# Inverse norms in seven VectorE operations instead of eight, and another order of the calls on four engines

## The chip, the cores and the metric

The kernel runs as one program on the 8 cores of one Trainium2 chip. Each core takes one sequence of the batch (256 tokens, 128 channels); the cores exchange nothing. The time is device microseconds of the slowest core, the median of repeated executions. All times below are microseconds (us) unless they are marked ns.

## The reference

The output is `x + attention(xn) + layers(xn)` with `xn` the normalised input. The first attention is small. Nearly all of the work is `layers`: six times an attention layer (16 heads of 64, windows of 32 tokens that also see the window before) and a gated feed-forward layer.

```python
def attn_layer(x, Wqkv, qs, ksc, Wo):
    q, k, v = (sh(t) for t in jnp.split(x @ Wqkv, 3, -1))
    q = l2norm(q) * qs
    k = l2norm(k) * ksc
    q = q * cos * scale + rotate_half(q) * sin * scale
    k = k * cos * inv + rotate_half(k) * sin * inv
    out = local_attention(q, k, v)
    return out @ Wo

def ffn_layer(x, g, bln, W1, b1, W2, b2):
    xn = (x - mu) / jnp.sqrt(var + 1e-05) * g + bln
    a, gate = jnp.split(xn @ W1 + b1, 2, -1)
    return a * jax.nn.gelu(gate, approximate=False) @ W2 + b2

def l2norm(t):
    return t / jnp.maximum(jnp.linalg.norm(t, axis=-1, keepdims=True), 1e-12)

for i in range(DEPTH):
    x = attn_layer(shift_tokens(x), ...) + x
    x = ffn_layer(shift_tokens(x), ...) + x
```

The change is in `l2norm`: one over the root of the sum of squares of each head of each token.

## The kernel before

Everything is float32. A **unit** `u` is one layer for one tile of 128 tokens: 6 layers x 2 tiles are 12 units, 0 to 11. A unit's heads are worked in two **chunks** `h` of 8 heads (512 columns). All five engines run programs that are written out by hand: a call such as `turn_keys(s, 0)` puts the instructions of one step of one unit and chunk into that engine's queue, with the semaphores that it waits for. An engine works through its queue strictly in order, so the order of the calls sets who waits behind whom. In the steady part each engine's program is a loop over `s`, in which the attention of unit s-1, the feed-forward layer of unit s-1 and the projections of unit s are interleaved. Below, **a** is the unit in attention and feed-forward, **b** = a+1 the unit that is being projected.

The steps of a unit, by engine:

- TensorE (PE). `project` makes keys, queries and values from `x_attn` (one product of 512 columns, two instructions in the trace). `turn_keys`, `turn_queries`, `turn_probs` and `turn_mixed` are four transposes each, into `turn_bank[0]` (keys, queries) or `turn_bank[1]` (probabilities, mixed values). Each of them waits until ScalarE has copied the one before out of the same bank. `mask` starts the bank of scores, `score` and `mix` are 16 small products each, `project_out` is the output projection, `centre` and `variance` are the statistics of the normalisation, `widen_gates`, `widen_values` and `narrow` are the feed-forward products. `spread_root` spreads the inverse deviation over all rows. `keep_busy` is a filler product on which nothing waits.
- VectorE (DVE). `rotate_cos`, `rotate_sin` (keys), `sum_squares`, `inverse_norms`, `peaks`, `below_peak`, `denominators`, `reciprocals`, `normalise`, `add_attention`, `scale_channels`, `variance_eps`, `spread_out`, `scale_gates`, `scale_values`, `gated`, `add_ffn`.
- ScalarE (ACT). `copy_queries`, `square`, the copies `value_out`, `key_out`, `query_out`, `probs_out` and `mixed_out` out of the PSUM banks, `numerators` (Exp), `square_centred`, `gelu`, and `load_table`, which loads the table of Gelu or of Exp.
- GpSimd (POOL). `rotate_queries`, `add_keys`, `add_queries`, `norm_keys` and `norm_queries` (rotated value times inverse norm), `layer_tables`, and `inverse_root(u)`, the inverse deviation from `veps`.
- SyncE (SP) issues the loads of weights and the copies of the values `vn` into `v2`. The change does not touch its order.

`inverse_norms(u, h, steps)` issues the named steps of a chunk's inverse norms. Each step waits for the one before by a semaphore. The input is `ssum[:, h]`, 16 numbers per partition (8 heads of keys and 8 of queries), the output `rnorm[:, h]`. Before the change there are eight steps: step 0 floors the sum (L869), step 1 makes a first guess from the bits of the number (L816), step 2 multiplies (L818), and steps 3 to 7 (L820 to L827) are `scalar_tensor_tensor` operations of two tensors. All of them read and write SBUF tiles of 16 columns.

## Time and profile before

| | |
|---|---|
| median of 3 runs | 273.56 us (273.19 to 275.26) |
| profiled execution, its own time | 273.13 us |
| its span on the slowest core (7) | 271.2 us (270.1 to 271.2 over the cores) |
| granted TensorE clock | 1.0 of full speed on every core |
| TensorE busy | 253.7 us, 94% of the span |
| VectorE, ScalarE, GpSimd busy | 231.4, 192.5 and 162.9 us |

The span is the time from the first to the last instruction; 1.9 us lie around it. A busy TensorE in this table includes the tail of each product that the next one overlaps. The rest of the trace is read by start times: within one engine, the distance from one start to the next is what an operation costs its successor.

### The profile page before, as it was taken

What the parts mean: (1) busy time and instruction counts of PE and PEld (TensorE: products, weight loads), DVE (VectorE), ACT (ScalarE), POOL (GpSimd) and SP (SyncE); (2) the same over time, 40 slices, a digit from 0 to 9 for tenths busy, and PEclk for the clock granted to TensorE, in tenths of its full rate; (3) what the DMA queues carried; (4) which work ended last, traced back from release to release, by engine and by line L of the source; (5) the groups of instructions that cost most, each with busy time, mean ns of one, the idle gap of its engine ahead of it and who ended that gap; (6) DMA issues with size and microseconds to landing.
All of it is one profiled execution on the core that took longest, in us unless ns stands there. A gap on an engine that the chain in (4) does not pass through costs nothing.

```text
span 271.2 us, 7671 instructions; the slowest of 8 cores (270.1 to 271.2 us)
## 1 busy us (share of the span) xinstructions
PE 253.7 (94%) x2646; PEld 176.7 (65%) x2646; DVE 231.4 (85%) x585; ACT 192.5 (71%) x354; POOL 162.9 (60%) x182
## 2 busy tenths in 40 slices
PE   8979899998999999999999999999999999998785
PEld 8735676576676577576667667567567567566564
DVE  5798988998998998998998998998998998897624
ACT  6758578588588588588578578678678677678532
POOL 6779393586386387387387377378378377457000
PEclk9999999999999999999999999999999999999999
DMA  6944625805624714723824634823733712303200
GB/s 151 281 147 109 163 84 127 193 17 126 148 80 98 191 49 112 172 69 86 180 73 99 162 92 93 167 75 79 174 101 82 201 56 69 89 4 74 66 10 12
DMA packets 18039, 29.58 MB, mean 109 GB/s; under 512 B 3024, under 2 KB 5328, under 8 KB 18000
## 3 DMA queue, kind: packets, MB, share of 16 engines
q1 hardware_dynamic: 17712, 28.95, 43.1%
q8 instruction: 22, 0.36, 0.5%
q10 hardware_dynamic: 288, 0.13, 0.2%
q14 instruction: 17, 0.14, 0.2%
HBM read 17.14 MB, written 0.13 MB: 64 GB/s over the span
## 4 chain that ended last, share of the span: by engine, by line
PE 58%; DVE 12%; issue 6%; ACT 5%; POOL 3%; ACTq 0%; DVEq 0%; POOLq 0%
PE proj L1324 21%; PE turn L1310 12%; PE mix L1403 8%; PE ffn L1425 7%; PE score L1371 4%; PE score L1358 2%; ACT gate L636 2%; DVE gate L951 2%; POOL rcos L436 1%; DVE hT L977 1%; POOL qkr L443 1%; DVE root L816 1%; DVE peak L879 1%; PE stats L1434 1%; ACT L630 1%
## 5 line engine op out<-in xcount | busy, mean ns | idle before, releaser
L1324 PE MATMUL proj<-wqkv,x_attn 128*128 128x512 f32 x144 | 76.7, 617 | 2.0 <-ACT sq L560 0.5
L436 POOL TENSOR_TENSOR rcos<-rcos,rsin 128x512 f32<-128x512 f32 x24 | 30.5, 1272 | 27.6 <-DVE rsin L857 21.3
L452 POOL TENSOR_TENSOR rsin<-q_raw,tables 128x512 f32<-128x512 f32 x24 | 30.5, 1271 | 22.3 <-ACT q_raw L567 22.3
L459 POOL TENSOR_TENSOR rcos<-rcos,rsin 128x512 f32<-128x512 f32 x24 | 30.5, 1272 | 14.3 <-DVE root_h L820 11.3
L560 ACT ACTIVATE sq<-proj 128x512 f32<-128x512 f32 x48 | 28.2, 599 | 11.4 <-PE proj L1324 6.8
L848 DVE TENSOR_TENSOR rcos<-proj,tables 128x512 f32<-128x512 f32 x48 | 33.0, 688 | 3.6 <-ACT sq L560 2.1
L1310 PE MATMUL turn<-ident,qkr 128*128 128x128 f32 x192 | 30.1, 280 | 2.1 <-POOL qkr L443 0.9
L834 DVE TENSOR_REDUCE ssum<-sq 128x16 f32<-128x1024 f32 x24 | 29.2, 1217 | 3.0 <-ACT sq L560 2.7
L466 POOL TENSOR_TENSOR qkr<-rcos,rnorm 128x512 f32<-128x512 f32 x24 | 25.0, 1043 | 10.5 <-issue 8.4
L1403 PEld LDWEIGHTS mix<-v,pT 128*32 128x32 f32 x768 | 19.8, 109 | 17.5 <-ACT pT L610 10.3
L443 POOL TENSOR_TENSOR qkr<-rcos,rnorm 128x512 f32<-128x512 f32 x24 | 25.0, 1042 | 10.1 <-issue 7.4
L590 ACT ACTIVATE k<-turn 64x512 f32<-64x512 f32 x48 | 28.1, 586 | 3.6 <-PE turn L1310 2.9
L1324 PEld LDWEIGHTS proj<-wqkv,x_attn 128*128 128x128 f32 x144 | 21.8, 189 | 12.4 <-issue 8.9
L630 ACT ACT_TABLE_LOAD x23 | 29.5, 1283 | 0.4
L619 ACT ACTIVATE oT<-turn 128x512 f32<-128x512 f32 x24 | 14.3, 596 | 21.5 <-PE turn L1310 21.4
L1310 PEld LDWEIGHTS turn<-ident,qkr 128*128 128x128 f32 x192 | 21.3, 141 | 12.2 <-issue 5.3
L1403 PE MATMUL mix<-v,pT 128*32 128x128 f32 x768 | 25.9, 275 | 1.5 <-DMA v<-vn 0.8
L1371 PE MATMUL score<-k,qT 128*32 128x128 f32 x768 | 25.9, 275 | 0.9 <-ACT k L590 0.5
L1425 PE MATMUL ffn<-oT,wo 128*128 128x128 f32 x192 | 25.2, 282 | 0.7 <-ACT oT L619 0.7
L1425 PEld LDWEIGHTS ffn<-oT,wo 128*128 128x128 f32 x192 | 23.3, 191 | 2.3 <-ACT oT L619 1.6
L1371 PEld LDWEIGHTS score<-k,qT 128*32 128x32 f32 x768 | 19.8, 109 | 6.2 <-issue 4.0
L892 DVE TENSOR_REDUCE den<-probs 128x8 f32<-128x512 f32 x24 | 16.3, 680 | 6.1 <-ACT probs L604 6.1
(118 smaller groups left out, 482.9 us busy)
## 6 DMA issues: line engine op xcount, KB each, us to landing
wqkv<-in_Wqkv_dram SPq DMA_DIRECT2D x36, 256.0 KB, 5.2
v<-vn SPq DMA_DIRECT2D x72, 128.0 KB, 2.4
wo<-in_Wo_dram SPq DMA_DIRECT2D x12, 256.0 KB, 5.2
v<-vn SPq DMA_DIRECT2D x36, 64.0 KB, 2.0
w<-in_W_dram SPq DMA_DIRECT2D x6, 342.0 KB, 5.7
w<-in_W_dram SPq DMA_DIRECT2D x6, 192.0 KB, 6.0
rotary<-in_rotary_dram SPq DMA_DIRECT2D x2, 160.0 KB, 6.5
rotary<-in_rotary_dram SPq DMA_DIRECT2D x2, 128.0 KB, 4.8
```

What stands on the lines that cost most here:

```text
L436: nc.gpsimd.tensor_tensor(rcos[:, h, K], rcos[:, h, K], rsin[:, h, K], ALU.add).then_inc(k_added[h], 1)
L452: nc.gpsimd.tensor_tensor(halves(rsin[:, h, Q]), halves(q_raw[:, h])[:, :, ::-1, :], rotary_table(u, Q, 1), ALU.mult).then_inc(q_rotated_s ...
L459: nc.gpsimd.tensor_tensor(rcos[:, h, Q], rcos[:, h, Q], rsin[:, h, Q], ALU.add).then_inc(q_added[h], 1)
L560: nc.scalar.activation(sq[:, h, i], proj_bank[i][:, :], ACT.Square).then_inc(squared[i][h], 1)
L630: nc.scalar.activation(unused[:, column:column + 1], minus_half[:, 0:1], function).then_inc(table_loads, 1)
L834: nc.vector.tensor_reduce(ssum[:, h], sq[:, h].rearrange("p i (h d) -> p (i h) d", d=DIM_HEAD), AX.X, ALU.add).then_inc(summed[h], 1)
L848: nc.vector.tensor_tensor(halves(rcos[:, h, i]), halves(proj_bank[i][:, :]), rotary_table(u, i, 0), ALU.mult).then_inc(rotated_cos[i][h], 1)
L1310: return nc.tensor.transpose(out, in_, ident[:, :])
L1324: nc.tensor.matmul(proj_bank[h if i == V else i][:, :], x_attn[:, tokens(u)], wqkv[:, layer(u) % 2, h, i], start=True, stop=True).then_inc ...
L1371: last = nc.tensor.matmul(score_bank[rows, p * P:(p + 1) * P], qT[:, h, p, rows], window_keys(t, w, h, p), start=False, stop=True, skip_gr ...
L1403: last = nc.tensor.matmul(mix_bank[rows, p * P:(p + 1) * P], pT[:, h, p, rows], v2[:, t * TWIN + w, :, h, p * DIM_HEAD:(p + 1) * DIM_HEAD] ...
L1425: last = nc.tensor.matmul(ffn_bank[:, 0:P], wo[:, layer(u), h, p], oT[:, h, p], start=(h == 0 and p == 0), stop=(h == 1 and p == PAIRS - 1))
```

## The change

First, the inverse norms take seven steps. The tile `root` has eight planes of 16 columns per chunk and takes the place of four tiles. Steps 0, 1, 3 and 5 are `tensor_scalar` operations whose input is one plane read three times (a broadcast of 3 x 16) and whose output is three planes at once, written as one run of 48 columns. Steps 2, 4 and 6 multiply three planes with each other, as a `tensor_reduce` with the operation mult. The polynomials have other coefficients.

Second, the calls on TensorE, VectorE, ScalarE and GpSimd stand in another order, in the first units, in the loops and in the last units. The loops now take in unit 1 and unit 10.

Third, in several functions the waits of one instruction stand in another order among themselves.

```diff
-ROOT_STEPS = 8
+ROOT_STEPS = 7
+ROOT_PLANES = 8
...
-        floored = sb("floored", [P, 2, 2 * CHEADS])
-        root = sb("root", [P, 2, 2 * CHEADS])
-        root_h = sb("root_h", [P, 2, 2 * CHEADS])
-        root_p = sb("root_p", [P, 2, 2 * CHEADS])
+        root = sb("root", [P, 2, ROOT_PLANES, 2 * CHEADS])
...
-            def root_step_of(k, x, y, h, p, out):
+            def three(plane):
+                return plane.rearrange("p (o d) -> p o d", o=1).broadcast_to([P, 3, 2 * CHEADS])
+
+            def root_step_of(k, h):
+                planes = root[:, h]
+                def flat(first):
+                    return planes[:, first:first + 3].rearrange("p k d -> p (k d)")
+                def product(first, last, step, out):
+                    return nc.vector.tensor_reduce(out, planes[:, first:last + 1:step].rearrange("p k d -> p d k"), AX.X, ALU.mult)
+                if k == 0:
+                    return nc.vector.tensor_scalar(flat(0), three(ssum[:, h]), NORM_FLOOR, None, ALU.max)
                 if k == 1:
-                    return nc.vector.tensor_scalar(y.bitcast(I32), x.bitcast(I32), -0.5, GUESS, ALU.mult, ALU.add)
+                    return nc.vector.tensor_scalar(flat(1).bitcast(I32), three(planes[:, 0]).bitcast(I32), -0.5, GUESS,
+                                                   ALU.mult, ALU.add)
                 if k == 2:
-                    return nc.vector.tensor_tensor(h, x, y, ALU.mult)
+                    return product(0, 2, 1, planes[:, 4])
                 if k == 3:
-                    return nc.vector.scalar_tensor_tensor(h, h, ROOT_GAIN, y, ALU.mult, ALU.mult)
+                    return nc.vector.tensor_scalar(flat(5), three(planes[:, 4]), ROOT_LIN, ROOT_ONE, ALU.mult, ALU.add)
...
+                if k == 5:
+                    return nc.vector.tensor_scalar(flat(0), three(planes[:, 7]), LAST_LIN, LAST_ONE, ALU.mult, ALU.add)
+                return product(1, 5, 2, rnorm[:, h])
...
@@ the last products of the program on TensorE
             project_out(11, 1)
-            keep_busy(1, 2 * P, turn_bank[0])
             centre(11)
-            keep_busy(1, 2 * P, turn_bank[0])
             variance(11)
-            keep_busy(1, HALF, turn_bank[0])
             widen_gates(11)
             spread_root(11)
-            keep_busy(1, 2 * P, turn_bank[0])
             widen_values(11)
```

**TensorE, from the feed-forward products of unit a to the score of its second chunk.** `ident,qkr` is a turn of keys or queries, `ident,probs` a turn of probabilities, `windows16` the mask, `proj0<-wqkv` a projection into the bank of the keys, `proj1` into that of the queries; the values of chunk 0 or 1 go into the bank of that number. Before:

```order
L1458 MATMUL stats<-xnT,w1 114x129 x3
L1310 MATMUL turn0<-ident,qkr 128x128 x4
L1448 MATMUL mix<-ident,rstd 128x128
L1458 MATMUL ffn<-xnT,w1 114x129 x3
L1371 MATMUL score<-k2,qT 32x128 x16
L1310 MATMUL turn0<-ident,qkr 128x128 x4
L1474 MATMUL stats<-hT,w2 128x128 x3
L1310 MATMUL turn0<-ident,qkr 128x128 x4
L1358 MATMUL score<-windows16,ident16 128x512
L1324 MATMUL proj0<-wqkv,x_attn 128x512
L1310 MATMUL turn1<-ident,probs 128x128 x4
```

After, from the second projection of the values on:

```order
L1205 MATMUL proj1<-wqkv,x_attn 128x512
L1345 MATMUL stats<-xnT,w1 114x129 x3
L1335 MATMUL mix<-ident,rstd 128x128
L1191 MATMUL turn0<-ident,qkr 128x128 x4
L1345 MATMUL ffn<-xnT,w1 114x129 x3
L1255 MATMUL score<-k2,qT 32x128 x16
L1191 MATMUL turn0<-ident,qkr 128x128 x4
L1361 MATMUL stats<-hT,w2 128x128 x3
L1239 MATMUL score<-windows16,ident16 128x512
L1191 MATMUL turn0<-ident,qkr 128x128 x4
L1191 MATMUL turn1<-ident,probs 128x128 x4
L1205 MATMUL proj0<-wqkv,x_attn 128x512
```

The second projection of the values now stands between the variance and the gates' products. `spread_root` (`mix<-ident,rstd`) stands ahead of the turn of the queries. The mask of the second chunk stands ahead of the keys' turn, and the turn of the first chunk's probabilities ahead of the projection of the keys.

**VectorE, the inverse norms of unit b's second chunk and what follows them.** `veps<-mix` is `variance_eps`, `spread<-mix` is `spread_out`. Before (the floor stands ahead of the first of these rows):

```order
L869 TENSOR_SCALAR floored<-ssum 128x16
L923 TENSOR_SCALAR xnT<-stats,vectors 128x128
L929 TENSOR_SCALAR veps<-mix 128x1
L816 TENSOR_SCALAR root<-floored 128x16
L818 TENSOR_TENSOR root_h<-floored,root 128x16
L820 SCALAR_TENSOR_TENSOR root_h<-root_h,root 128x16
L822 SCALAR_TENSOR_TENSOR root_p<-root_h 128x16
L824 SCALAR_TENSOR_TENSOR root_h<-root_h,root_p 128x16
L826 SCALAR_TENSOR_TENSOR root_p<-root_p,root_h 128x16
L827 SCALAR_TENSOR_TENSOR rnorm<-root_p,root 128x16
L943 COPY spread<-mix 128x128
L951 TENSOR_TENSOR gate<-stats,spread 114x384
```

After:

```order
L773 TENSOR_REDUCE ssum<-sq 128x16
L859 TENSOR_SCALAR xnT<-stats,vectors 128x128
L865 TENSOR_SCALAR veps<-mix 128x1
L754 TENSOR_SCALAR root<-ssum 128x48
L756 TENSOR_SCALAR root<-root 128x48
L751 TENSOR_REDUCE root<-root 128x16
L761 TENSOR_SCALAR root<-root 128x48
L751 TENSOR_REDUCE root<-root 128x16
L765 TENSOR_SCALAR root<-root 128x48
L751 TENSOR_REDUCE rnorm<-root 128x16
L904 TENSOR_TENSOR b1<-stats,vectors 114x3
L879 COPY spread<-mix 128x128
```

The row `b1<-stats` stands there in the first unit of a layer alone. The floor moved behind `veps`, and the seven new steps stand where seven of the eight old ones stood. In the first chunk of the loop (not shown) the rotation of the queries, `rotate_cos(b, 0, Q)`, moved ahead of `denominators(a, 1)`, and the six steps 1 to 6 stand singly between larger operations. On ScalarE `load_table(a, Exp)` moved ahead of `query_out(b, 1)`, and in the second chunk `square(b, 1, Q)` moved ahead of `mixed_out(a, 1)`, `copy_queries(b, 1)` behind it.

**GpSimd, one turn of the loop.** L452 is `rotate_queries`, L459 `add_queries`, L443 `norm_keys`, L466 `norm_queries`, L472 `inverse_root`, L436 `add_keys` (L450, L457, L441, L464, L470 and L434 after). Before:

```order
L459 TENSOR_TENSOR rcos<-rcos,rsin 128x512
L443 TENSOR_TENSOR qkr<-rcos,rnorm 128x512
L452 TENSOR_TENSOR rsin<-q_raw,tables 128x512
L459 TENSOR_TENSOR rcos<-rcos,rsin 128x512
L466 TENSOR_TENSOR qkr<-rcos,rnorm 128x512
L472 TENSOR_TENSOR rstd<-veps,minus_half 128x1
L466 TENSOR_TENSOR qkr<-rcos,rnorm 128x512
L436 TENSOR_TENSOR rcos<-rcos,rsin 128x512
L443 TENSOR_TENSOR qkr<-rcos,rnorm 128x512
L421 TENSOR_TENSOR tables<-rotary 128x128
```

After:

```order
L457 TENSOR_TENSOR rcos<-rcos,rsin 128x512
L441 TENSOR_TENSOR qkr<-rcos,rnorm 128x512
L450 TENSOR_TENSOR rsin<-q_raw,tables 128x512
L464 TENSOR_TENSOR qkr<-rcos,rnorm 128x512
L470 TENSOR_TENSOR rstd<-veps,minus_half 128x1
L457 TENSOR_TENSOR rcos<-rcos,rsin 128x512
L434 TENSOR_TENSOR rcos<-rcos,rsin 128x512
L464 TENSOR_TENSOR qkr<-rcos,rnorm 128x512
L441 TENSOR_TENSOR qkr<-rcos,rnorm 128x512
L434 TENSOR_TENSOR rcos<-rcos,rsin 128x512
```

`norm_queries(b, 0)` and `inverse_root(a)` now come straight behind the second rotation of the queries. The two additions of the second chunk come behind `inverse_root`, ahead of both norms of that chunk.

## Rows read from the trace of the kernel before

**Rows 1.** The timeline, VectorE's `variance_eps` of three units: start us, us, engine, line, operation

```profile
39.52 0.16 DVE L929 TENSOR_SCALAR veps<-mix 128x1 f32<-128x1 f32 x1 [0.26 <-PE mix L1442]
...
142.21 0.16 DVE L929 TENSOR_SCALAR veps<-mix 128x1 f32<-128x1 f32 x1
...
162.72 0.16 DVE L929 TENSOR_SCALAR veps<-mix 128x1 f32<-128x1 f32 x1
```

**Rows 2.** The timeline, VectorE and GpSimd in the steady part (units 5 and 6)

```profile
139.03 1.27 POOL L452 TENSOR_TENSOR rsin<-q_raw,tables 128x512 f32<-128x512 f32 x1
...
140.13 1.22 DVE L834 TENSOR_REDUCE ssum<-sq 128x16 f32<-128x1024 f32 x1
...
141.66 1.05 POOL L466 TENSOR_TENSOR qkr<-rcos,rnorm 128x512 f32<-128x512 f32 x1
...
142.29 0.45 DVE L816 TENSOR_SCALAR root<-floored 128x16 int32<-128x16 int32 x1
...
142.78 0.18 DVE L818 TENSOR_TENSOR root_h<-floored,root 128x16 f32<-128x16 f32 x1
```

**Rows 3.** The timeline, TensorE from `turn_keys(a, 1)` to the first projection of values

```profile
147.57 0.66 PE L1310 MATMUL turn<-ident,qkr 128*128 128x128 f32 x4
...
148.28 1.10 PE L1324 MATMUL proj<-wqkv,x_attn 128*128 128x512 f32 x2
...
153.26 0.66 PE L1310 MATMUL turn<-ident,probs 128*128 128x128 f32 x4
...
154.74 1.08 PE L1403 MATMUL mix<-v,pT 128*32 128x128 f32 x32
...
155.75 0.66 PE L1310 MATMUL turn<-ident,on 128*128 128x128 f32 x4
...
156.53 1.10 PE L1324 MATMUL proj<-wqkv,x_attn 128*128 128x512 f32 x2
...
157.46 0.60 PE L1310 MATMUL turn<-ident,on 128*128 128x128 f32 x4
...
157.90 2.06 PE L1425 MATMUL ffn<-oT,wo 128*128 128x128 f32 x16
...
159.95 1.10 PE L1324 MATMUL proj<-wqkv,x_attn 128*128 128x512 f32 x2
```

**Rows 4.** The timeline, VectorE and ScalarE behind that projection of keys

```profile
149.43 0.69 DVE L848 TENSOR_TENSOR rcos<-proj,tables 128x512 f32<-128x512 f32 x1
...
150.04 0.68 DVE L857 TENSOR_TENSOR rsin<-proj,tables 128x512 f32<-128x512 f32 x1
...
151.06 0.69 DVE L879 TENSOR_REDUCE peak<-score 128x8 f32<-128x512 f32 x1 [0.23 <-PE score L1371]
...
151.79 0.69 DVE L886 TENSOR_TENSOR probs<-score,peak 128x512 f32<-128x512 f32 x1
...
152.59 0.62 ACT L604 ACTIVATE probs<-probs 128x512 f32<-128x512 f32 x1
```

**Rows 5.** The timeline, the feed-forward products and ScalarE, ahead of rows 3

```profile
142.18 0.91 PE L1458 MATMUL stats<-xnT,w 128*114 128x128 f32 x6
...
143.36 0.39 PE L1448 MATMUL mix<-ident,rstd 128*128 128x128 f32 x2
...
144.90 0.99 ACT L636 ACTIVATE gate<-gate,b 114x128 f32<-114x128 f32 x3 [0.25 <-DVE gate L951]
...
146.66 1.28 ACT L630 ACT_TABLE_LOAD   x1
```

**Rows 6.** The timeline of the first 30 us

```profile
19.00 0.97 DVE L824 SCALAR_TENSOR_TENSOR root_h<-root_h,root_p 128x16 f32<-128x16 f32 x1
...
29.01 1.08 PE L1403 MATMUL mix<-v,pT 128*32 128x128 f32 x32 [0.78 <-DMA v<-vn]
```

**Rows 7.** The timeline of the last unit, GpSimd and TensorE

```profile
264.08 0.55 POOL L472 TENSOR_TENSOR rstd<-veps,minus_half 128x1 f32<-128x1 f32 x1 [14.43 <-DVE veps L929]
...
265.27 0.39 PE L1448 MATMUL mix<-ident,rstd 128*128 128x128 f32 x2
```

More of the change, by code:

```diff
@@ L1276, in _ @@
             scale_gates(10)
+            peaks(11, 0)
+            below_peak(11, 0)
             scale_values(10)
@@ L1279, in _ @@
             gated(10, 0)
[L1280 to L1284 removed]
             peaks(11, 1)
             below_peak(11, 1)
+            denominators(11, 0)
             reciprocals(11, 0)
+            gated(10, 1)
+            normalise(11, 0)
+            gated(10, 2)
             denominators(11, 1)
[L1289 to L1290 removed]
             reciprocals(11, 1)
             normalise(11, 1)
+            add_ffn(10)
             add_attention(11)
@@ L1638, in _ @@
[L1638 to L1653 removed]
+            mix(10, 0)
```

535 lines of the change are left out of this document (171 added, 364 removed).

## The prediction

> **What bounds the kernel now.** I read the table first: TensorE is busy 94% of the span, VectorE 85%. Then I read one operation that comes once in each unit, `variance_eps`. It starts at 39.52 in unit 0, at 142.21 in unit 5 and at 162.72 in unit 6 [rows 1]: 20.54 and 20.51 us to the unit. Ten such periods are three quarters of the time, so a tenth of a us in the period is 1 us at the end. Then I read the starts on TensorE through one period [rows 3]. From the keys' turn of the second chunk (147.57) to `veps` (162.72) are 15.15 us, in which TensorE is nearly the whole chain. Small waits remain: the turn at 155.75 is followed by a projection at 156.53, 0.78 later, where a turn ahead of other work costs 0.44 (157.46 to 157.90) to about 0.50; that projection waits until VectorE has rotated the queries. From `veps` (142.21) to the keys' turn (147.57) are 5.36 us, and there TensorE isn't the bound. The chain goes over GpSimd's `rstd`, the spread, the gates, Gelu, the table load and, beside it, over the inverse norms and GpSimd's four passes for the second chunk.
>
> What the new steps are for shows in rows 2. GpSimd works on the queries' norm from 141.66 to 142.71. VectorE's step 1, 16 columns, starts at 142.29 and takes 0.45 us, to 142.74; the step behind it takes 0.18. So a small step that meets a pass of GpSimd ends when that pass ends. The reduction at 140.13 started while GpSimd's pass from 139.03 was running and took its usual 1.22. In the first units the same thing is dearer: step 5 takes 0.97 [rows 6].
>
> **The change part by part.** I write K for the start of the keys' turn of the second chunk, V for the start of `veps`, and walk the new order with the distances of the rows.
>
> (1) The seven steps by themselves. A step of 16 columns that depends on the one before costs 0.21 from start to start (0.18 [rows 2] and 0.03 to hand over). A wider step has 32 more columns; by the sum of squares and the peaks (1024 columns 1.22, 512 columns 0.69 [rows 2, 4]) a column costs 0.001, so 0.03 more: 7 x 0.24 = 1.68 against 8 x 0.21 = 1.68. By itself that is nothing. Bounds: 0.21 to 0.35 a step, the upper one if the strided reads of three planes or the broadcast are slow. What can go is the stall behind GpSimd: 0.28 a unit at step 1 (0.45 less 0.17).
>
> (2) From V to the next K. Before, the spread went out at 143.36 and Gelu began at 144.90 [rows 5], 1.54 later, of which some 0.1 was the norms' last step on VectorE. Now the second projection of the values (0.93, as 156.53 to 157.46) stands between variance and gates. The gates' products then begin at about V+0.80, the spread some 0.75 later (their 0.91 less the overlap), Gelu 1.45 after that: V+3.0. GpSimd has `rstd` ready long before, since its queue now reaches it while idle. The norm steps behind `veps` end at V+0.16+1.68 = V+1.84; the spread's copy can't come before V+1.98. So they are hidden, with 0.14 of slack. Gelu takes 0.99, the table load and what belongs to it 1.40 (146.66 to the Exp's place in the queue), and only then comes the copy of the queries, 0.6, and 0.12 to TensorE. The keys' turn needs that copy, since both turns use one bank: K = V + 3.0 + 1.0 + 1.4 + 0.72 = V+6.1, against V+5.36 before. GpSimd's side is not later: `rstd` 0.55, two passes of 1.27 and two of 1.05 behind V+0.2 end near V+5.5. The mask of the second chunk now stands ahead of the keys' turn; it waits for `below_peak`, which I find within 0.1 of the same time.
>
> (3) From K to V. The keys' turn and the turn of probabilities now come ahead of the projection of the keys: K+1.00. From there as in rows 3 and 4: 1.15 to the first rotation (148.28 to 149.43), 0.61 for each rotation, 0.73 for the peaks (151.06 to 151.79), 0.80 to Exp, 0.67 to the next turn (152.59 to 153.26). That is K+5.57; before it was 5.69. Then 1.48 to the second mix, 1.01 to the turn, and 0.50 to the projection: the 0.28 of waiting is gone, as the rotation of the queries now comes ahead of `denominators`. Then 0.93 and 0.44, 2.05 for the output projection, and 0.15 for two ties on ScalarE, where the squares now stand ahead of `mixed_out(a, 1)` and of the values' projection. Here K+12.13. The rest was 2.77 (159.95 to 162.72); it loses a projection (0.93) and gains a mask (0.25): 2.1. V = K+14.2.
>
> The new period is 6.1 + 14.2 = 20.3 by the bare sum, against 20.51. The walk meets five ties of under 0.15 us, and a second pass over them gave 20.57. I take 20.45: 9 x 0.06 = 0.5 us gained from unit 0 to unit 9, with bounds of 20.2 and 20.8.
>
> (4) The first units. The steps of chunk 0 no longer stall, three fillers move, and the tail of the norms isn't between them and the keys' turn. With the same distances the copy of the values of the second chunk ends at 19.9 in place of 21.5, and the mix, which waits for the values' transfer (29.01 [rows 6]), comes about as much earlier. The queries' copy of the second chunk takes 0.35 of it back in the chain of scores. I take `veps` of unit 0 at 37.8 in place of 39.52: 1.7 us. Bounds: 0.5 to 2.
>
> (5) The last units. In unit 10 the first mixed turn ahead of the second mix costs 0.2. In unit 11 the keys' copy no longer waits behind the Exp table load, so turns and mixes come 0.45 earlier. Fillers held the gates and with them the spread, which went at 265.27; `rstd` was ready at 264.63 [rows 7], so without it the spread can go at 264.67, 0.6 earlier. The fillers now stand behind the last real product and run beside the output transfer. Together -0.85. Whether the clock holds without them no row of the old order shows; it was 1.0 throughout, and gaps of TensorE there stay under 1 us.
>
> (6) Waits in another order cost or give at most some hundredths each; I take nothing, and leave 0.05 a unit in the bounds.
>
> Sum: 1.7 + 0.5 + 0.85 = 3.05 us off the profiled 273.13, so 270.1. The median is 0.4 above the profiled execution: 270.5.
>
> **A rule weighed.** Rows 2 show the stalls; they don't show a `tensor_scalar` of the new form. The Trainium skill, page "SBUF — State Buffer", section "Who interferes with whom", says that a VectorE instruction with two SBUF inputs, or one that runs in a two-port mode, takes turns with GpSimd, whole instruction against whole instruction, and that `tensor_reduce` never does; by that rule the stalls of rows 2 are the port. The page "VectorE: DVE Perf Modes", section "What auto-detection actually checks", lets a one-source operation into the two-port mode only if the outermost counts of source and destination are both even or equal. Here they are 3 and 48, so by it all seven steps are free of the stall; the sum above stays as it is.
>
> **The rivals.**
>
> (A) The new `tensor_scalar` steps stall as L816 did. For it: L816 and the new steps are the same kind of operation. Against: the other shape. GpSimd now runs two passes of 1.27 just while the second chunk's steps are in VectorE's queue (before, it stood idle there), so steps 1, 3 and 5 would each wait for the end of a pass. `rnorm` and the spread's copy behind it would come about 1.8 us later in each unit: 10 x 1.8 = +18, some 288 us. It decides as soon as one such step takes over 0.5.
>
> (B) Slower, by dearer steps. The chain of seven has 0.14 us of slack before the spread's copy. At 0.24 a step it is hidden; from 0.26 a step it sets the gates, Gelu, the table load and K. At 0.33 a step it is 2.3 us, 0.5 over the slack, on ten units +5 against the forecast: 275.5, and 0.35 a step gives 277. Speaks for it: strided reads, never seen in this trace. Against: the reciprocal and all small steps take under 0.2.
>
> (C) The ties fall the wrong way: the turn of probabilities ahead of the projection of keys makes VectorE start later than I have it, or the mask holds the keys' turn. 0.25 a unit: 273.2, no change.
>
> (D) TensorE closes up more. Its bare distances add to 19.3 a unit; if half of the waits that I put into K+5.57 and V+6.1 don't arise, the period is 20.1: -3.5, 267.
>
> **How the numbers follow.** The forecast (own range 269 to 272.3) has 0.40, (C) 0.22, (D) 0.18, (B) 0.13, (A) 0.04, and 0.03 for a gain beyond (D). The range runs from 266.3 to 276.6: it leaves out (A), the upper end of (B), and the last case. A measurement of this kernel tells about 1%, 2.7 us, from no change. Faster by over 1% is below 270.8: just over half of the forecast, (D) and the last case, 0.45. Slower by over 1% is above 276.3: (A), half of (B) and a little of (C), 0.15. The rest is 0.40.
>
> **What would show it.** In the changed profile: `veps` of unit 0 near 37.8; its distance from unit to unit 20.3 to 20.6; no small step of the norms over 0.3 us, with GpSimd working beside it; Gelu at V+3.0; the keys' turn at V+6.1 right behind the copy of the queries; the projection of the queries of chunk 1 0.5 behind the turn ahead of it; the last spread right behind `rstd`. The prediction is wrong if a step of the norms takes more than 0.26, or if the period comes out over 20.8 or under 20.2 from a wait that the walk doesn't have.

## The result, and the profile after

The changed kernel takes 262.96 us (median of 4 runs, 262.14 to 264.19); the kernel before takes 273.66 beside it (4 runs, 273.19 to 275.26). The ratio is 0.961, with a 95% interval of 0.957 to 0.965: 10.7 us faster, against 3 us forecast, and below the low end of the range, 266.3. The profiled execution took 262.14 us with a span of 260.3. In some executions of the experiments below, cores of a die ran at a granted clock of 0.89; they are left out, except for the order alone and the three by sixteen, in which every execution had cores below full clock.

The table of the page of the changed kernel: busy time, share of the span, instructions.

```profile
PE 243.9 (94%) x2646; PEld 174.0 (67%) x2646; DVE 219.9 (84%) x561; ACT 192.2 (74%) x354; POOL 162.4 (62%) x182
```

TensorE's share didn't move: it has the same 2646 instructions in a span that is 10.9 us shorter, and its busy time fell along with the span, from 253.7 to 243.9. So busy time, as the page counts it, isn't the work alone. The timeline, `veps` of units 0, 5, 6 and 11, answers to [rows 1]:

```profile
37.08 0.15 DVE L865 TENSOR_SCALAR veps<-mix 128x1 f32<-128x1 f32 x1
...
135.90 0.15 DVE L865 TENSOR_SCALAR veps<-mix 128x1 f32<-128x1 f32 x1
...
155.52 0.15 DVE L865 TENSOR_SCALAR veps<-mix 128x1 f32<-128x1 f32 x1
...
253.70 0.16 DVE L865 TENSOR_SCALAR veps<-mix 128x1 f32<-128x1 f32 x1
```

Unit 0 begins 2.4 us earlier than in [rows 1] (1.7 forecast). From unit 5 to 6 are 19.62 us, where 20.51 were before and 20.45 were forecast; below, "the period" is the mean distance of `veps` from unit 3 to unit 9: 19.68 here, 20.48 before. Behind the last `veps` are 6.6 us of span, against 7.35 before (271.2 less 263.85).

The same view, VectorE and GpSimd behind `veps` of unit 5, answers to [rows 2]:

```profile
135.97 0.19 DVE L754 TENSOR_SCALAR root<-ssum 128x48 f32<-128x48 f32 x1
136.13 0.55 POOL L470 TENSOR_TENSOR rstd<-veps,minus_half 128x1 f32<-128x1 f32 x1 [0.29 <-DVE veps L865]
136.65 1.27 POOL L457 TENSOR_TENSOR rcos<-rcos,rsin 128x512 f32<-128x512 f32 x1
136.67 0.20 DVE L761 TENSOR_SCALAR root<-root 128x48 f32<-128x48 f32 x1
136.91 0.21 DVE L751 TENSOR_REDUCE root<-root 128x16 f32<-128x48 f32 x1
137.15 0.20 DVE L765 TENSOR_SCALAR root<-root 128x48 f32<-128x48 f32 x1
137.39 0.21 DVE L751 TENSOR_REDUCE rnorm<-root 128x16 f32<-128x48 f32 x1
137.55 0.29 DVE L879 COPY spread<-mix 128x128 f32<-128x128 f32 x1
```

Steps 3 to 6 (the last four rows of the norms, from 136.67 on) all start while GpSimd's pass from 136.65 to 137.92 is running, and none takes over 0.21. The stall of [rows 2] is gone, though GpSimd now works exactly there. From the first step to the spread's copy are 1.58 us.

TensorE through one period answers to [rows 3]:

```profile
141.65 0.62 PE L1191 MATMUL turn<-ident,qkr 128*128 128x128 f32 x4
...
142.57 1.02 PE L1205 MATMUL proj<-wqkv,x_attn 128*128 128x512 f32 x2
...
146.96 0.65 PE L1191 MATMUL turn<-ident,probs 128*128 128x128 f32 x4 [0.25 <-ACT probs L578]
...
149.42 0.66 PE L1191 MATMUL turn<-ident,on 128*128 128x128 f32 x4
149.91 1.02 PE L1205 MATMUL proj<-wqkv,x_attn 128*128 128x512 f32 x2
...
151.32 2.01 PE L1312 MATMUL ffn<-oT,wo 128*128 128x128 f32 x16
153.16 1.11 PE L1205 MATMUL proj<-wqkv,x_attn 128*128 128x512 f32 x2
...
155.15 1.10 PE L1205 MATMUL proj<-wqkv,x_attn 128*128 128x512 f32 x2
```

The turn at 149.42 is followed by the projection of the queries 0.49 later, in place of 0.78: it waits no more. The output projection at 151.32 gives way to the projection of the values after 1.84, in place of 2.05. VectorE's first rotation answers to [rows 4]:

```profile
143.63 0.69 DVE L796 TENSOR_TENSOR rsin<-proj,tables 128x512 f32<-128x512 f32 x1 [0.63 <-PE proj L1205]
```

And the stretch behind `veps` of unit 6 answers to [rows 5]:

```profile
156.09 0.82 PE L1345 MATMUL stats<-xnT,w 128*114 128x129 f32 x6
...
156.75 0.39 PE L1335 MATMUL mix<-ident,rstd 128*128 128x128 f32 x2
...
158.12 0.99 ACT L610 ACTIVATE gate<-gate,b 114x128 f32<-114x128 f32 x3
...
159.12 1.28 ACT L604 ACT_TABLE_LOAD   x1
...
160.53 0.59 ACT L573 ACTIVATE qT<-turn 128x512 f32<-128x512 f32 x1
```

In the first units [rows 6] the mix that waited for the values' transfer until 29.01 now starts at 26.88 and waits for nothing, and in the last unit [rows 7] the spread follows right behind `rstd`:

```profile
26.88 1.08 PE L1290 MATMUL mix<-v,pT 128*32 128x128 f32 x32
...
253.94 0.55 POOL L470 TENSOR_TENSOR rstd<-veps,minus_half 128x1 f32<-128x1 f32 x1 [15.79 <-DVE veps L865]
254.54 0.49 PE L1335 MATMUL mix<-ident,rstd 128*128 128x128 f32 x2
```

### The profile page after: what moved, and what is told of

It is laid out like the page before. It is cut to its first block and busy times, and to the rows that moved or that the text cites. A ratio compares the mean times of both kernels' runs of the same rounds, so it can differ in the third digit from the quotient of the medians.

```text
span 260.3 us, 7647 instructions; the slowest of 8 cores (259.3 to 260.3 us)
## 1 busy us (share of the span) xinstructions
PE 243.9 (94%) x2646; PEld 174.0 (67%) x2646; DVE 219.9 (84%) x561; ACT 192.2 (74%) x354; POOL 162.4 (62%) x182
## 5 line engine op out<-in xcount | busy, mean ns | idle before, releaser
L434 POOL TENSOR_TENSOR rcos<-rcos,rsin 128x512 f32<-128x512 f32 x24 | 30.6, 1277 | 42.2 <-DVE rcos L787 36.6
L441 POOL TENSOR_TENSOR qkr<-rcos,rnorm 128x512 f32<-128x512 f32 x24 | 25.0, 1043 | 17.2 <-DVE rnorm L751 17.2
L450 POOL TENSOR_TENSOR rsin<-q_raw,tables 128x512 f32<-128x512 f32 x24 | 30.5, 1270 | 7.6 <-ACT q_raw L541 7.5
L457 POOL TENSOR_TENSOR rcos<-rcos,rsin 128x512 f32<-128x512 f32 x24 | 30.5, 1272 | 3.7 <-DVE rcos L787 3.5
L1191 PEld LDWEIGHTS turn<-ident,qkr 128*128 128x128 f32 x192 | 22.0, 141 | 12.4 <-POOL qkr L464 8.4
L464 POOL TENSOR_TENSOR qkr<-rcos,rnorm 128x512 f32<-128x512 f32 x24 | 25.2, 1049 | 0.0
L1312 PE MATMUL ffn<-oT,wo 128*128 128x128 f32 x192 | 24.4, 279 | 0.0
L796 DVE TENSOR_TENSOR rsin<-proj,tables 128x512 f32<-128x512 f32 x24 | 16.4, 685 | 6.3 <-PE proj L1205 6.3
```

The costliest lines, as they stand in the source:

```text
L434: nc.gpsimd.tensor_tensor(rcos[:, h, K], rcos[:, h, K], rsin[:, h, K], ALU.add).then_inc(k_added[h], 1)
L450: nc.gpsimd.tensor_tensor(halves(rsin[:, h, Q]), halves(q_raw[:, h])[:, :, ::-1, :], rotary_table(u, Q, 1), ALU.mult).then_inc(q_rotated_s ...
L457: nc.gpsimd.tensor_tensor(rcos[:, h, Q], rcos[:, h, Q], rsin[:, h, Q], ALU.add).then_inc(q_added[h], 1)
L1191: return nc.tensor.transpose(out, in_, ident[:, :])
L1312: last = nc.tensor.matmul(ffn_bank[:, 0:P], wo[:, layer(u), h, p], oT[:, h, p], start=(h == 0 and p == 0), stop=(h == 1 and p == PAIRS - 1))
```

## The experiments

Every kernel ran beside the kernel before on its chip; ratios are to that kernel, with the 95% interval where enough runs gave one. The column "period" is worked out as above, from the starts of `veps` of units 3 and 9 on one core; for the order alone and the three by sixteen it holds units at different clocks.

| kernel | time, us | ratio | period, us |
|---|---|---|---|
| before | 273.66 | 1 | 20.48 |
| changed | 262.96 | 0.961 (0.957 to 0.965) | 19.68 |
| changed again | 263.69 | 0.963 (0.954 to 0.972) | 19.68 |
| steps alone | 272.8 | 0.998 (0.994 to 1.003) | 20.42 |
| order alone | 309.6 | 1.130 (1.123 to 1.136) | 23.8 |
| three by sixteen | 297.7 | 1.086 (1.076 to 1.097) | 22.6 |
| steps and GpSimd | 285.0 | 1.038 (1.030 to 1.046) | 21.67 |
| old waits | 263.3 | none | 19.8 |
| GpSimd old | 269.4 | 0.979 (0.975 to 0.983) | 20.41 |
| values first | 268.4 | none | 20.32 |
| TensorE old | 269.8 | 0.985 (0.978 to 0.993) | 20.35 |
| VectorE old | 266.5 | 0.972 (0.967 to 0.978) | 20.08 |
| rotation late | 264.7 | none | 19.89 |
| projection first | 263.8 | 0.961 (0.952 to 0.970) | 19.86 |
| squares late | 263.8 | 0.959 (0.954 to 0.965) | 19.68 |
| old tail | 265.1 | 0.965 (0.956 to 0.974) | 19.68 |
| copy before load | 278.1 | 1.011 (1.004 to 1.019) | 21.13 |
| queries first | 274.1 | 0.998 (0.994 to 1.002) | 20.57 |
| norm first | none | none | 19.69 |
| norm and projection | 263.7 | none | 19.68 |

### Steps or order

Steps alone: the kernel before with the seven new steps, everything else in the old order.

```diff
-ROOT_STEPS = 8
+ROOT_STEPS = 7
...
-root_step_of(k, floored[:, h], root[:, h], root_h[:, h], root_p[:, h],
-             rnorm[:, h]).then_inc(root_step[h], 1)
+root_step_of(k, h).then_inc(root_step[h], 1)
```

> The seven new steps in the old order of all calls (the call of an eighth step is dropped where it stood). Theory S (the new steps pay because they do not stall behind GpSimd, and the order rests on that): in the old order the stall on the path is small, 0.28 us a unit at step 1 and about 2.5 us in the first 22 us; I expect 269 to 271.5, every small step of the norms at 0.21 or less. Rival T (the new order alone gives the gain, the form of the steps is without effect): 273 to 274.

Order alone: the changed kernel with the old eight steps in its places. It computes the norms with the old polynomials.

```diff
...
-return nc.vector.tensor_scalar(flat(5), three(planes[:, 4]), ROOT_LIN, ROOT_ONE, ALU.mult, ALU.add)
+return nc.vector.scalar_tensor_tensor(h, h, ROOT_GAIN, y, ALU.mult, ALU.mult)
...
```

> The new order with the eight old steps (the eighth straight behind the seventh; the wait orders are the new ones). Theory S: behind veps GpSimd now runs two passes of 1.27 us beside the second chunk's steps, each two-input step and each tensor_scalar that meets one ends with it; the inverse norms and the spread's copy come 1.5 to 2.5 us later in each unit: 278 to 288. Rival T: 263 to 266.

Three by sixteen: the changed kernel with the planes 18 columns apart in place of 16, so that a `tensor_scalar` step writes 3 pieces of 16 and no longer one piece of 48. Elements, values and order are the same.

```diff
-root = sb("root", [P, 2, ROOT_PLANES, 2 * CHEADS])
+root = sb("root", [P, 2, ROOT_PLANES, 2 * CHEADS + 2])
...
-planes = root[:, h]
+planes = root[:, h, :, 0:2 * CHEADS]
...
-return planes[:, first:first + 3].rearrange("p k d -> p (k d)")
+return planes[:, first:first + 3]
```

> The changed kernel with the planes 18 columns apart, so that the output of the four tensor_scalar steps is written as 3 x 16 and no longer as one run of 48. Input and output now have the same outermost count. If the shape decides over the stall (the rule weighed in the prediction), steps 0, 1, 3 and 5 stall behind GpSimd's passes, single ones take up to 1.2 us, and the time is 270 to 282. If tensor_scalar of an SBUF tile beside GpSimd does not stall by itself in this form, or the shape does not matter: 262 to 264, and no step over 0.25 us.

The steps alone give nothing: 0.998, although no step stalls any more. Theory S had asked for 269 to 271.5. The start doesn't gain either: `veps` of unit 0 starts at 38.70 to 39.85 over the cores, before at 38.43 to 39.52. The order alone costs 13%, more than the 278 to 288 us expected. Together they gain 3.9%, so neither is the cause by itself: the new order can't be had with steps that stall, and the new steps have nothing to win in the old one. The timeline of the order alone, VectorE and GpSimd behind `veps` of unit 3 (at 112.11):

```profile
112.86 1.29 POOL L459 TENSOR_TENSOR rcos<-rcos,rsin 128x512 f32<-128x512 f32 x1
113.05 1.13 DVE L750 SCALAR_TENSOR_TENSOR root_p<-root_h 128x16 f32<-128x16 f32 x1
114.11 1.27 POOL L436 TENSOR_TENSOR rcos<-rcos,rsin 128x512 f32<-128x512 f32 x1
114.22 1.20 DVE L752 SCALAR_TENSOR_TENSOR root_h<-root_h,root_p 128x16 f32<-128x16 f32 x1
```

Step L750 starts behind the start of the pass at 112.86 and ends at 114.18, when that pass has ended (114.15); step L752 meets the next pass (ends 115.38) and ends at 115.42. Each 0.17 us step costs over a microsecond. The same stretch of the three by sixteen:

```profile
111.04 1.27 POOL L457 TENSOR_TENSOR rcos<-rcos,rsin 128x512 f32<-128x512 f32 x1
111.27 1.10 DVE L761 TENSOR_SCALAR root<-root 128x48 f32<-128x48 f32 x1
112.40 0.21 DVE L751 TENSOR_REDUCE root<-root 128x16 f32<-128x48 f32 x1
112.64 0.94 DVE L765 TENSOR_SCALAR root<-root 128x48 f32<-128x48 f32 x1
```

The `tensor_scalar` at 111.27 ends at 112.37, behind the pass that ends at 112.31; the `tensor_reduce` at 112.40, with the next pass running, takes 0.21; the `tensor_scalar` at 112.64 again takes 0.94. The time, 297.7, is beyond the 270 to 282 expected. The groups by line, of the three by sixteen and of the changed kernel: busy us, mean ns of one.

```profile
L761 DVE TENSOR_SCALAR root<-root 128x48 f32<-128x48 f32 x24 | 19.2, 802 | 0.5
```

```profile
L761 DVE TENSOR_SCALAR root<-root 128x48 f32<-128x48 f32 x24 | 4.8, 200 | 0.4
```

Two spare columns between planes turn 0.20 us into 0.80. So the layout of the destination frees these steps, not the operation `tensor_scalar`: rival (A) is what this change would have been with another layout, slower than the kernel before. The Trainium skill, page "VectorE: DVE Perf Modes", section "What auto-detection actually checks", ties the two-port mode to the outermost counts of source and destination, both even or equal: 3 and 3 here, 3 and 48 in the changed kernel. By that rule the first may stall and the second not; both traces agree, with 0.80 and 0.20 us.

Not all of the 13% and the 8.6% is stalls. In both kernels the mean granted clock of a unit lies between 0.81 and 1.00 and differs from unit to unit, on every core but one. Of the order alone, two units of core 1, from `veps` to `veps`, and a stretch of core 2 of about a unit (columns: stretch and length, busy us with instructions of PE, PEld, DVE, ACT and POOL, granted clock, DMA):

```profile
86.97:109.63 22.66, 19.82 (x215) 13.43 (x214) 20.66 (x50) 15.35 (x29) 13.14 (x15) 1.00 0.39 101
109.63:133.79 24.16, 21.38 (x215) 14.38 (x214) 20.58 (x48) 15.38 (x29) 13.11 (x15) 0.93 0.41 99
```

```profile
112.10:135.80 23.70, 22.51 (x213) 15.73 (x216) 20.71 (x48) 15.51 (x29) 13.12 (x14) 0.81 0.40 101
```

The two units of core 1 have the same four stalled steps, 1.13, 1.19, 0.73 and 0.86 us in the first and within 0.02 of that in the second. At full clock (2.4 GHz) the unit takes 22.66, which is 2.2 over the kernel before and 3.0 over the changed one: that is what the stalls cost. At means of 0.93 and 0.81, between the levels of 1.2 and 2.4 GHz, it takes 24.16 and 23.70: the lower clock costs 1.0 to 1.5 on top. In the three by sixteen one core, core 3, was at full clock in each of its units; one of them:

```profile
106.30:128.34 22.04, 19.74 (x215) 13.44 (x214) 20.00 (x45) 15.33 (x29) 13.11 (x15) 1.00 0.40 109
```

Its period is 22.11 and its span 289.1. That is some 18 us or 7% over the kernel before (270.1 to 271.2) and 29 over the changed one, at full clock; the rest of the 8.6% goes with the clock.

Steps and GpSimd: the steps alone, with GpSimd's whole program of the changed kernel on top. The order of one turn of its loop, as an edit:

```diff
-add_queries(s - 1, 1)
 norm_queries(s - 1, 0)
 inverse_root(s - 2)
-norm_queries(s - 1, 1)
+add_queries(s - 1, 1)
 add_keys(s - 1, 1)
+norm_queries(s - 1, 1)
 norm_keys(s - 1, 1)
```

> The kernel before with the seven new steps and, beyond them, only GpSimd's new order (TensorE, VectorE and ScalarE as before). If GpSimd's order alone carries the gain that its old order takes away from the changed kernel (0.74 us a unit), period 20.45 - 0.7 = 19.7, total 265. Rival: it pays only together with the projection ahead of the gates and with the norm steps behind veps, so here the period stays 20.3 to 20.6, or grows where GpSimd now waits for operands that VectorE makes late: total 271 to 280.

It is slower by 1.2 us a unit, more than the rival gave it. The row that says why, on TensorE, ahead of the turn of the second chunk's queries:

```profile
150.69 0.66 PE L1288 MATMUL turn<-ident,qkr 128*128 128x128 f32 x4 [1.27 <-POOL qkr L464]
```

The norm now comes behind two additions, and TensorE, which in the old order is already there, waits 1.27 us for it. On ScalarE the copy of this turn starts at 151.39, `veps`+5.02, and the load of the Exp table, which here still stands behind the copy, at `veps`+5.63; in the kernel before they start at `veps`+3.83 and +4.45. The spread is early enough, at `veps`+1.00. So this loss is GpSimd's order against ScalarE's, and says nothing of the spread.

### Which engine's order

Each kernel of this part is the changed kernel with one engine's order, or one call, put back.

GpSimd old, again as the order of one turn:

```diff
 rotate_queries(s, 1)
+add_queries(s, 1)
 norm_queries(s, 0)
 inverse_root(s - 1)
-add_queries(s, 1)
-add_keys(s, 1)
 norm_queries(s, 1)
+add_keys(s, 1)
 norm_keys(s, 1)
```

> The changed kernel with only GpSimd's loop back in its old order: the addition for the second chunk's queries comes ahead of the first chunk's norm and of rstd, and the keys' passes last. Theory G (the spread's path is what the new order shortened: rstd is reached while GpSimd is idle): rstd starts about 1.0 us later behind veps (veps+1.25 in place of veps+0.23), the spread about 0.6 later, and with it gates, Gelu, table load and the copy of the queries: period 19.68 + 0.6 = 20.3, total 263 + 6 = 269. Rival N (many small terms, GpSimd has slack): period 19.7 to 19.85, total 263 to 264.5.

Values first:

```diff
-variance(s - 2)
 project(s - 1, 1, V, (s - 1, 1, Q))
+variance(s - 2)
```

> The changed kernel with the second projection of the values back ahead of the variance product on TensorE. Theory G: veps comes 0.8 later on its side of the unit, and the spread behind it at veps+1.15 with nothing to hide rstd's 0.55: period +0.7 to +0.85, total 270 to 271.5. Rival N (the same sum of TensorE work, only in another order): period +0.1 at most, total 263 to 264.

Theory G held for both, a little short of its numbers in the second. GpSimd old, with `veps` at 138.80:

```profile
140.06 0.55 POOL L470 TENSOR_TENSOR rstd<-veps,minus_half 128x1 f32<-128x1 f32 x1
...
140.67 0.49 PE L1336 MATMUL mix<-ident,rstd 128*128 128x128 f32 x2 [0.48 <-POOL rstd L470]
```

`rstd` starts at V+1.26 and the spread at V+1.87, where the changed kernel has V+0.23 and V+1.23: 0.64 later, and the period grows by 0.73. In the values first, with `veps` at 138.72 on core 3, `rstd` starts in time (138.96 to 139.51), but on TensorE only the gates' products, from 138.55 on, stand in front of the spread:

```profile
137.54 1.02 PE L1205 MATMUL proj<-wqkv,x_attn 128*128 128x512 f32 x2
...
139.56 0.49 PE L1335 MATMUL mix<-ident,rstd 128*128 128x128 f32 x2
```

The spread goes as soon as `rstd` is there, at V+0.84, but the whole projection now lies ahead of `veps` and hides nothing: the period grows by 0.64. The new program needs both moves: with either of them put back it loses 0.64 to 0.73, most of its 0.8. No run puts back both, so how far these two losses are the same one isn't shown.

TensorE old (the loop's other moves are those of the change, undone):

```diff
+mask(s - 1, 0)
 turn_probs(s - 2, 1, (s - 2, 0, PROBS))
 ...
-centre(s - 2)
-mask(s - 1, 0)
 turn_keys(s - 1, 0, (s - 2, 1, K))
-variance(s - 2)
+centre(s - 2)
 project(s - 1, 1, V, (s - 1, 1, Q))
+variance(s - 2)
```

> The changed kernel with TensorE's loop back in its old order (masks, centring, variance, gates and the turn of probabilities in the old places). The values' projection alone cost 0.64 a unit and the turn of probabilities 0.18; if they add up: period 19.68 + 0.8 to 1.0 = 20.5 to 20.7, total 271 to 273. Rival (the moved products overlap, the wait for rstd is the only loss): 20.3, total 269.

VectorE old:

```diff
-rotate_cos(s, 0, Q)
 ...
 denominators(s - 1, 1)
 ...
+rotate_cos(s, 0, Q)
 ...
 sum_squares(s, 1)
+inverse_norms(s, 1, (0,))
 scale_channels(s - 1)
 variance_eps(s - 1)
-inverse_norms(s, 1, (0, 1, 2, 3, 4, 5, 6))
+inverse_norms(s, 1, (1, 2, 3, 4, 5))
 add_folded(s - 1, 1)
+inverse_norms(s, 1, (6,))
 spread_out(s - 1)
```

> The changed kernel with VectorE's loop back in its old order from unit 2 on (new seven steps): the first norm step ahead of veps, the last behind the first gate product, the rotations of the keys and queries in the old places, the reciprocals first. If the gain of the period sits in the pair GpSimd and TensorE: period 19.9 to 20.1 (0.2 for the queries' rotation), total 265 to 267. Rival (VectorE's order is needed as much): period 20.4 or more, total 270 and above.

TensorE's whole old order costs 0.67, no more than its one projection: the rival was right that the moves overlap. VectorE's costs 0.4, of which one call explains half:

Rotation late:

```diff
-rotate_cos(s, 0, Q)
 ...
 denominators(s - 1, 1)
 ...
 reciprocals(s - 1, 1)
+rotate_cos(s, 0, Q)
```

> The changed kernel with the rotation of the queries of chunk 0 (rotate_cos, 0.68 us on VectorE) back behind the denominators and reciprocals. My sum: the 0.28 us that TensorE waited there in the old order comes back, period +0.28, total 263 + 2.8 = 265.8. Rival (the wait is taken up by other slack before veps): period +0.05 or less, total about 263.3.

It cost 0.21 a unit, three quarters of the 0.28 that I summed; the output projection is followed by the projection of the values after 1.90 there, in place of 1.84.

Projection first:

```diff
-turn_probs(s - 1, 0, (s - 2, 1, MIXED))
 project(s, 0, K, (s - 1, 0, V))
+turn_probs(s - 1, 0, (s - 2, 1, MIXED))
```

> The changed kernel with the keys' projection of the next unit ahead of the turn of probabilities, behind the second chunk's turn. If VectorE's rotations start the chain from the keys' turn on (it idles 0.63 us for this projection): rotations, peaks and Exp 0.4 us earlier, period -0.2 to -0.4, total 259 to 261. Rival: the turn of probabilities, 0.93 later, holds the copy on ScalarE and the first mix, or the scores behind it: period 0 to +0.3, total 263 to 266.

Squares late:

```diff
 mixed_out(s - 2, 0)
-square(s - 1, 1, Q)
-mixed_out(s - 2, 1)
 copy_queries(s - 1, 1)
+mixed_out(s - 2, 1)
+square(s - 1, 1, Q)
 square(s - 1, 1, K)
```

> The changed kernel with ScalarE's squares of the second chunk back behind the copies of the mixed values. My walk had the squares ahead of the copies hold the second projection of the output and the values by 0.15 us a unit; if so this order gains it: period 19.68 - 0.15 = 19.5, total about 261.5. Rival: the squares set the sum on VectorE, which now stands right ahead of the centring and veps: sum of squares 0.3 to 0.6 later, veps and the norm steps behind it: period +0.1 to +0.5, total 264 to 268.

The projection first cost 0.18, as its rival had it. The squares cost and gave nothing, and neither theory of mine for them held. In the squares late the projection of the values still follows the output projection after 1.85 us (152.99 to 154.84 on core 4), so the tie of 0.15 that I had put there doesn't exist, in either order.

Old waits: in 14 helpers, the waits ahead of an instruction stand in their old order again, one of them for instance so:

```diff
-pool.wait_ge(k_rotated_sin[h], u + 1)
 pool.wait_ge(rotated_cos[K][h], u + 1)
+pool.wait_ge(k_rotated_sin[h], u + 1)
```

> The changed kernel with the waits of one instruction in the order they had before, in 14 functions; nothing else. By the prediction's part 6 some hundredths a unit: 262.5 to 263.5. If the order of the waits is part of the gain that I did not forecast: 264.5 or more.

Old tail:

```diff
...
 project_out(11, 0)
 project_out(11, 1)
+keep_busy(1, 2 * P, turn_bank[0])
 centre(11)
+keep_busy(1, 2 * P, turn_bank[0])
 variance(11)
+keep_busy(1, HALF, turn_bank[0])
 widen_gates(11)
 spread_root(11)
+keep_busy(1, 2 * P, turn_bank[0])
 widen_values(11)
 keep_busy(1, 2 * P, turn_bank[0])
...
 narrow(11, 1)
 narrow(11, 2)
-keep_busy(1, 2 * P, turn_bank[0])
-keep_busy(1, HALF, turn_bank[0])
-keep_busy(1, 2 * P, turn_bank[0])
-keep_busy(1, 2 * P, turn_bank[0])
```

> The changed kernel with its fillers at the end back between the last real products. My step 5: the last spread waits for the fillers again, 0.6 us later, and nothing before it moves: the tail from the last veps to the end 6.6 + 0.6 = 7.2, total 263.6. Rival: the fillers hid behind rstd, 0 to 0.1 us.

The old waits cost about 0.1 us a unit. The time rests on one execution, but the period is 19.78 to 19.79 on all eight cores, and 19.67 to 19.68 on those of the changed kernel. With the old tail the period is the same and the last spread comes late again, `veps` at 255.79:

```profile
257.22 0.39 PE L1335 MATMUL mix<-ident,rstd 128*128 128x128 f32 x2
```

That is 1.43 behind `veps`, as before (265.27 less 263.85), against 0.84 in the changed kernel: 0.6, as forecast.

### What sets the keys' turn

Copy before load, on ScalarE, and norm first, on GpSimd:

```diff
-load_table(s - 2, ACT.Exp)
 query_out(s - 1, 1)
+load_table(s - 2, ACT.Exp)
```

```diff
-add_keys(s - 1, 1)
 norm_queries(s - 1, 1)
+add_keys(s - 1, 1)
```

Queries first has both of these moves; norm and projection has norm first and projection first.

> The changed kernel with the copy of the second chunk's turned queries ahead of the Exp table load on ScalarE (both stand behind Gelu). If that copy sets the keys' turn, as my walk has it, the turn comes up to 1.3 us earlier on its side and is then set by the norms on GpSimd or by the mask: period -0.1 to -0.5, total 258 to 262. Rival: a copy between Gelu and the load costs a table load of its own or pushes Exp back: period 0 to +0.3, total 263 to 266.

> The changed kernel with two moves: on GpSimd the queries' norm of the second chunk ahead of the addition of the keys (norm_queries, add_keys in place of add_keys, norm_queries), and on ScalarE the copy of the second chunk's turned queries ahead of the Exp table load. Theory X (the keys' turn waits for this copy, and the copy for both the table load and, 0.1 us less late, the queries' norm on GpSimd): the queries' norm ends 1.2 us earlier, the copy comes 1.2 earlier, the keys' turn is then set by GpSimd's norm of the keys: period -0.25 to -0.4, total 259 to 261; the cost of the copy move alone (period 21.13 in place of 19.68) is gone. Rival Y (Exp, now 0.2 to 0.3 behind, sets the scores of the second chunk): period -0.1 to +0.3, total 262 to 266.

> The changed kernel with one move on GpSimd: the queries' norm of the second chunk ahead of the addition of the keys. If only the table load on ScalarE held the copy of the turned queries, nothing is gained at the keys' turn: period 19.6 to 19.7, total 262.5 to 263.5. Rival (the queries' norm held the turn, the turn the first layer's narrow products behind it on TensorE, and those x_attn and the next keys' projection): period -0.1 to -0.4, total 259 to 262.

> The changed kernel with the queries' norm of the second chunk ahead of the addition of the keys on GpSimd, and the next unit's keys' projection ahead of the turn of probabilities on TensorE. The projection alone cost 0.18 a unit, perhaps since x_attn, which it reads, was ready only 0.3 us before it; with x_attn 0.5 earlier it goes right behind the keys' turn and VectorE's rotations start up to 0.45 earlier: period -0.05 to -0.3, total 260 to 262.5. Rival: the turn of probabilities and the scores behind it are what the unit waits for: period +0.1 to +0.2, total 264 to 265.

The copy ahead of the load lengthens the unit by 1.45, far beyond both expectations, and queries first by 0.89, beyond both of its own. ScalarE in the copy before load, on core 5, `veps` at 165.74:

```profile
170.73 0.60 ACT L573 ACTIVATE qT<-turn 128x512 f32<-128x512 f32 x1 [1.41 <-PE turn L1191]
171.34 1.28 ACT L604 ACT_TABLE_LOAD   x1
```

The copy waits 1.41 us for a turn that waits for GpSimd's norm, and now the load stands behind it. In the changed kernel the load fills just that wait. With the norm moved ahead as well (queries first) the copy comes at 145.15 with `veps` at 140.71, 0.57 earlier than in the changed kernel, but the load and Exp behind it come later, and TensorE waits for the probabilities:

```profile
147.16 0.61 ACT L578 ACTIVATE probs<-probs 128x512 f32<-128x512 f32 x1
...
147.83 0.66 PE L1191 MATMUL turn<-ident,probs 128*128 128x128 f32 x4 [0.78 <-ACT probs L578]
```

Exp starts at V+6.45, against 141.40, V+5.50, in the changed kernel, and the projection of the keys stands behind that turn. So the load, the copy and Exp are one chain, and its parts only change places. The norm first takes the wait away from TensorE (changed kernel, then norm first):

```profile
140.21 0.66 PE L1191 MATMUL turn<-ident,qkr 128*128 128x128 f32 x4 [0.49 <-POOL qkr L464]
```

```profile
139.69 0.66 PE L1191 MATMUL turn<-ident,qkr 128*128 128x128 f32 x4
```

and the period stays at 19.69 (read on core 0; it has no time of its own). The load still starts at V+3.57 and the copy at V+4.97, so GpSimd's norm has half a microsecond of slack, and the table load alone holds the copy and with it the keys' turn. Norm and projection together give 19.68 as well: the 0.18 that projection first alone cost is gone, and the gain that I expected isn't there either. No version here beats the changed kernel; several equal it.

## Why the prediction was wrong, step by step

The direction was right, and the sum too small by 7.5 us. **The step that failed is the period: 20.45 forecast, 19.68 measured.** From unit 0 to unit 9 the changed kernel takes 177.5 us and the kernel before 184.6: 7.0 gained, where the forecast had 0.5. That is 6.5 of the miss; the start adds 0.7 and the last units 0.6 (all of the profiled executions). The path was the one described; its terms in (2) and (3) were mis-sized, nearly all to the same side. The largest is the output projection with its ties, priced at 2.20 and measured at 1.84:

| term of (2) or (3) | forecast | unit 5 to 6 |
|---|---|---|
| V to gates, spread, Gelu | 0.80, 1.55, 3.0 | 0.57, 1.23, 2.60 |
| Gelu to K | 3.1 | 3.15 |
| K to the projection, to the first rotation | 1.00, 2.15 | 0.92, 1.98 |
| K to the second turn of probabilities | 5.57 | 5.31 |
| from there to the output projection | 4.36 | 4.36 |
| output projection with its ties | 2.20 | 1.84 |
| the rest to V | 2.1 | 2.36 |
| second pass of the walk | 0.15 | 0 |

The forecast of 20.45 against 19.62 in this unit is 0.83: 0.35 in V to K, 0.26 in K to the second turn, 0.36 at the output projection, 0.15 for the second pass, less 0.26 in the rest (0.03 is rounding).

Part (1), the steps: start to start they take 0.24 (135.97 to 136.19 to 136.43), 1.58 to the spread's copy against 1.68; none stalls. Right in mechanism. But the 0.14 of slack behind them wasn't there, since the spread came 0.32 earlier than I had it: the copy starts at 137.55, 0.16 behind the seventh step and 0.04 behind the end of the spread's product (137.13 to 137.51). So they are not hidden but level with the spread. In the old order the stall of 0.28 a unit was hardly on the path: steps alone took it away, and the period fell by 0.06.

Part (2), V to K: 6.1 forecast, 5.75 measured. The gates' products follow the values' projection 0.57 behind `veps`, not 0.80: that projection takes 0.94 and starts at 155.15, 0.37 ahead of `veps`, where my 0.80 left it 0.14. The rest of the chain, Gelu to K, was right within 0.05.

Part (3), K to V: 14.2 forecast, 13.87 measured. The largest term is the output projection. I had taken 2.05 from [rows 3] as its price, and 0.15 for ties. The projection behind it began at 159.95, and ScalarE's squares, which it also waits for, ended at 159.80 in the old order (timeline of the kernel before, ScalarE):

```profile
158.63 1.17 ACT L560 ACTIVATE sq<-proj 128x512 f32<-128x512 f32 x2
```

The old trace has the price without that wait too, in unit 10, in which no squares stand ahead of that projection (the last ones ended at 238.96):

```profile
240.79 2.01 PE L1425 MATMUL ffn<-oT,wo 128*128 128x128 f32 x16
242.63 1.02 PE L1324 MATMUL proj<-wqkv,x_attn 128*128 128x512 f32 x2
```

From start to start these are 1.84, as in the changed kernel. So 0.2 of the 2.05 was a wait, and I kept it at its old length, and added 0.15 for ties. Which move took it away is shown in part: the distance is 1.97 in steps alone, 1.90 in rotation late, 1.89 in VectorE old, and 1.84 to 1.85 in squares late and in TensorE old. So the new steps take 0.08 of it, the place of the squares on ScalarE nothing, and the rotation of the queries 0.05; the rest isn't separated.

Part (4): `veps` of unit 0 at 37.08, 37.8 forecast; the 2.4 gained is beyond the upper bound of 2. I had put part of it down to steps that no longer stall, and steps alone gains nothing there. Part (5): the last spread 0.6 earlier, as forecast and as the old tail shows; the stretch behind the last `veps` is 0.75 shorter. Part (6): about 0.1 a unit, where 0 to 0.05 was left.

The rivals. (A) didn't happen, and the three by sixteen shows how near it is: one layout away. Its 288 us are near what the core at full clock shows, a span of 289.1, but partly by luck: the stalls cost 2.4 us a unit (22.11 less 19.68), not 1.8, on top of an order that gains more than I had it. The lower clock, which it left out, brings the time to 298. (B) fell: steps at 0.24. (C) fell: the turn of probabilities ahead of the projection is worth 0.18 by the projection first, so the tie went the good way. (D), TensorE closing up more, is what happened, beyond its 20.1; it had 0.18, and 0.03 was left for more. The reason that it gave, waits that don't arise, was the right one, though more of them than its half went away: I had kept small waits of the old order as if they were part of the work behind them.

What stays open: which of VectorE's other moves make up the second half of its 0.4 us; which moves took away all of the 0.2 us wait at the output projection; and the costs of single orders (0.73, 0.64, 0.4 and 0.1, and 1.45 for ScalarE's table load) add up to far more than the 0.8, so no share of the gain can be given to one engine.

## What to carry to other kernels

When a distance between two starts is read from a trace as a price, look at every operand of the later one. If one of them ended just ahead of it, the distance may hold a wait; a unit of the same trace in which that operand was ready long before gives the bare price (1.84 here, where the others show 2.05). In a new order on several engines the moves depend on each other (here an early `rstd` and the product that hides it, or the place of GpSimd's norm and that of ScalarE's table load), and a part of it tried alone can lose more than the whole gains. When small VectorE steps run beside GpSimd, try the layout of the destination before the order of the calls. And before a ratio is put down to stalls, compare units at the same granted clock.

## What the runs showed that I had not expected

Two spare columns between the planes of a `tensor_scalar` output, 3 x 16 in place of 48 elements in a row, made the step 0.80 us in place of 0.20 with GpSimd at work beside it, while a `tensor_reduce` in the same place stayed at 0.21. In the two kernels with these stalls TensorE's granted clock was below full on most cores in every execution. It cost 1.5 us a unit in the order alone (22.66 at 1.00, 24.16 at 0.93) and 1.6 in the three by sixteen (22.18 at 1.00 on core 3, 23.81 at 0.93 on core 5 for the same unit). At 1.00 TensorE was busy 19.8 us of such a unit, and 18.8 of 19.6 in the changed kernel, whose profiled execution was at 1.00 throughout. No run here tells what made it fall.

A table load of 1.28 us that fills a wait costs nothing; moved behind the copy that waited, it cost 1.45 us a unit.
